# Weight preparation and the first expert choice moved into the score block, x loaded in eight pieces, a 16-bit bias product

### What does this kernel compute?

```python
x = x + attention0(ctx, ctx, layernorm(x), mask, w_out, b_out)   # ... out @ w_out.T + b_out
x = x + ffn0(layernorm(x), router_w, correction_bias, ...)       # choice of experts, below
x = x + attention1(ctx, layernorm(x), ...)
x = x + ffn1(layernorm(x), w_gate, w_up, w_down)                 # 4-bit blocks of 32, below

# ffn0: route
scores = sigmoid(xf @ router_w.T); sb = scores + correction_bias
group_scores = top_k(sb.reshape(S, 4, 4), 2)[0].sum(-1)
# the best 2 of 4 groups stay, the best 4 experts of those are taken
w = scores of the 4; w = w / (w.sum(-1) + 1e-20)

# ffn1: weights
s = max(max(abs(wb), -1) / 7, 1e-12)           # wb: blocks of 32 columns
wq = clip(round(wb / s), -8, 7) * s
```

### What does the change do?

x is loaded in eight pieces, and the statistics are an unrolled list. The three weights of ffn1 are loaded during attention0, and their preparation is spread over the groups of the score block, whose loops are unrolled. The first choice of experts, as a whole before ffn0's pipeline until now, goes to the same block in pieces. The bias of attention0 becomes three 16-bit parts in rows 0, 64 and 96 of one tile, multiplied by 16-bit ones.

```diff
 def load_first(nc, dram, T, bank):
...
-            load_x(0)
-            for k, name in enumerate(("w_gate", "w_up")):
-                sp.dma_start(raw[k][:, :, :].rearrange("p (j r) i -> p j (r i)", j=3), dram[name].rearrange("(j p) c -> p j c", p=P)).then_inc(w_in, 16)
-            sp.dma_start(raw[2][:, :, :].rearrange("p r i -> p (r i)"), dram["w_down"]).then_inc(w_in, 16)
-            load_x(1)
-            load_x(2)
-            load_x(3)
+            q = NB // 8
+            for k in range(8):
+                sp.dma_start(T["x"][:, k * q:(k + 1) * q, :],
+                             dram["x"][k * q:(k + 1) * q].rearrange("b t c -> t b c")).then_inc(x_in[k], 16)
...
-            nc.vector.tensor_copy(T["onerow_f"][:, :], T["ident"][:, 0:1].to_broadcast([P, P]))
-            statistics(0)
-            dve.wait_ge(w_in, 48)
-            for k in range(3):
-                quantise(k)
...
-            for k in range(1, 4):
-                statistics(k)
+            nc.vector.memset(T["ones_b"][:, :], 1.0)
+            dve.wait_ge(first_in, 64)
+            nc.vector.tensor_copy(T["bout_parts"][:, :], bias[:, :]).then_inc(part, 1)
+            dve.wait_ge(part, 1)
+            nc.vector.tensor_tensor(bias[64:P, :], bias[64:P, :], T["bout_parts"][64:P, :], ALU.subtract).then_inc(part, 1)
+            dve.wait_ge(part, 2)
+            nc.vector.tensor_copy(T["bout_parts"][64:P, :], bias[64:P, :]).then_inc(part, 1)
+            dve.wait_ge(part, 3)
+            nc.vector.tensor_tensor(T["bout_parts"][96:P, :], bias[96:P, :], T["bout_parts"][96:P, :], ALU.subtract)
+            for k in range(8):
+                dve.wait_ge(x_in[k], 16)
+                for b in range(k * NB // 8, (k + 1) * NB // 8):
+                    nc.vector.bn_stats(T["x_stats"][:, b, :], T["x"][:, b, :])
...
-            act.dma_start(T["bout_row"][0:1, :], dram["b_out0"].unsqueeze(0)).then_inc(first_in, 16)
+            for k in (0, 64, 96):
+                act.dma_start(bias[k:k + 1, :], dram["b_out0"].unsqueeze(0)).then_inc(first_in, 16)
...
 def attention0(nc, dram, T, bank, later, loaded):
...
+                if i < 3:
+                    to, source = T["f1_raw"][i - 1][:, :, :], dram[("w_gate", "w_up")[i - 1]]
+                    sp.dma_start(to.rearrange("p (j r) i -> p j (r i)", j=3), source.rearrange("(j p) c -> p j c", p=P)).then_inc(loaded, 16)
+                if i == 3:
+                    sp.dma_start(T["f1_raw"][2][:, :, :].rearrange("p r i -> p (r i)"), dram["w_down"]).then_inc(loaded, 16)
                 refill(i)
...
-                pe.matmul(Y, T["onerow_f"][:, :], T["bout_row"][:, :], start=True, stop=False)
+                pe.matmul(Y, T["ones_b"][:, :], T["bout_parts"][:, :], start=True, stop=False)
...
 def ffn0(nc, T, bank):
...
-            best_pairs(slice(0, 8), 0)
-            best_of_groups(0)
-            compare_groups(0)
-            rank_groups(0)
-            drop_groups(0)
-            fourth_expert(0)
-            first_of_equals(0)
-            expert_weights(slice(0, 8), 0)
             pipelined_deep(dve, NG, step)
...
+def score_all(nc, T, bank, xT_all, score, choice):
...
+                if n in (6, 8, 10):
+                    keep_weights(n // 2 - 3)
...
+                if n in (5, 7, 9):
+                    turn_weights((n - 5) // 2)
...
+            for n in range(NG):
                 wait(dve, turned, n - 1)
                 for k in range(4):
+                    nc.vector.tensor_scalar(xn[:, n % 2, k, :], T["x"][:, 4 * n + k, :], T["mean"][:, 4 * n + k, :], T["rstd"][:, 4 * n + k, :],
                                             ALU.subtract, ALU.mult).then_inc(xn_ready, 1)
+                if n in (1, 3, 5):
+                    divide(n // 2)
+                if n in (2, 4, 6):
+                    round_weights(n // 2 - 1)
+                if n == 7:
+                    dve.wait_ge(score_ready, 2)
+                    choice.best_pairs(dve, slice(0, 8), 0)
+                    choice.best_of_groups(dve, 0)
+                if n == 8:
+                    choice.compare_groups(dve, 0)
+                    choice.rank_groups(dve, 0)
+                if n == 9:
+                    choice.drop_groups(dve, 0)
+                if n == 10:
+                    choice.fourth_expert(dve, 0)
+                if n == 11:
+                    low_weights(0)
+                    low_weights(1)
+                if n == 12:
+                    choice.first_of_equals(dve, 0)
+                if n == 13:
+                    choice.expert_weights(dve, slice(0, 8), 0)
```

More of the change, by code:

```diff
@@ L17 @@
+from collections import namedtuple
 from contextlib import ExitStack
@@ L221, in load_first @@
     NB = T["batches"]
-    W = T["ffn1"]
     with ExitStack() as stack:
         core = Core(nc, stack)
[L226 to L231, removed]
+        x_in = [core.sem(f"x_in{k}") for k in range(8)]
         ident_in = core.sem("ident_in")
@@ L234, in load_first @@
         w_out0_in = core.sem("w_out0_in")
+        bias = core.sb("bout_rest", [P, P], F32)
+        part = core.sem("bout_part_done")
         zeroed = core.sem("zeroed")
[L236 to L239, removed]
         block = stack.enter_context(nc.Block())
@@ L261, in _ @@
         def _(dve):
[L262 to L286, removed]
@@ L309, in _ @@
+            for k in range(8):
+                dve.wait_ge(x_in[k], 16)
+                for b in range(k * NB // 8, (k + 1) * NB // 8):
+                    nc.vector.bn_stats(T["x_stats"][:, b, :], T["x"][:, b, :])
         @block.gpsimd
         def _(pool):
-            nc.gpsimd.memset(T["bout_row"][:, :], 0.0).then_inc(zeroed, 1)
+            nc.gpsimd.memset(bias[:, :], 0.0).then_inc(zeroed, 1)
         @block.scalar
@@ L317, in _ @@
             act.wait_ge(zeroed, 1)
-            act.dma_start(T["bout_row"][0:1, :], dram["b_out0"].unsqueeze(0)).then_inc(first_in, 16)
[L319 to L326, removed]
+            for k in (0, 64, 96):
+                act.dma_start(bias[k:k + 1, :], dram["b_out0"].unsqueeze(0)).then_inc(first_in, 16)
+            act.wait_ge(first_in, 64)
 def row_scales(nc, name, jobs):
@@ L779, in _, with expert_choice, groups_of, best_pairs @@
             pipelined_by_four(pe, NB, 3, step)
+ROUTE = 38
+Choice = namedtuple("Choice", "best_pairs best_of_groups compare_groups rank_groups drop_groups fourth_expert first_of_equals expert_weights step above share")
+def expert_choice(nc, T, core, score):
+    BIG = 1e30
+    V = nc.vector
+    wide = [P, 8, 16]
+    biased = core.sb("f0_biased", [P, 8, 16], F32)
+    hi2 = core.sb("f0_pair_max", [P, 32, 2], F32)
+    lo2 = core.sb("f0_pair_min", [P, 32, 2], F32)
+    best = core.sb("f0_best", [P, 32], F32)
+    second = core.sb("f0_second", [P, 32], F32)
+    third = core.sb("f0_third", [P, 32], F32)
+    over = core.sb("f0_over", [P, 8, 4, 4], F32)
+    tie = core.sb("f0_tie", [P, 8, 4, 4], F32)
+    left = core.sb("f0_left", [P, 8, 16], F32)
+    top8 = core.sb("f0_top8", [P, 8, 8], F32)
+    above = core.sb("f0_weight", [P, 8, 16], F32)
+    share = core.sb("f0_share", [P, 8, 1], F32)
+    route_step = core.sem("f0_route_step")
+    def groups_of(at):
+        return at[:, :, :].rearrange("p b (g e) -> p (b g) e", g=4)
+    def best_pairs(dve, at, base):
+        V.tensor_tensor(biased[:, :, :], score[:, at, :], T["router_bias"][:, :].unsqueeze(1).to_broadcast(wide), ALU.add).then_inc(route_step, 1)
+        dve.wait_ge(route_step, base + 1)
+        pairs = biased[:, :, :].rearrange("p b (g e t) -> p (b g) e t", g=4, e=2)
+        V.tensor_tensor(hi2[:, :, :], pairs[:, :, :, 0], pairs[:, :, :, 1], ALU.max).then_inc(route_step, 1)
+        V.tensor_tensor(lo2[:, :, :], pairs[:, :, :, 0], pairs[:, :, :, 1], ALU.min).then_inc(route_step, 1)
+    def best_of_groups(dve, base):
+        dve.wait_ge(route_step, base + 3)
+        V.tensor_tensor(best[:, :], hi2[:, :, 0], hi2[:, :, 1], ALU.max).then_inc(route_step, 1)
+        V.tensor_tensor(second[:, :], hi2[:, :, 0], hi2[:, :, 1], ALU.min).then_inc(route_step, 1)
+        V.tensor_tensor(third[:, :], lo2[:, :, 0], lo2[:, :, 1], ALU.max).then_inc(route_step, 1)
+        dve.wait_ge(route_step, base + 6)
+        V.tensor_tensor(second[:, :], second[:, :], third[:, :], ALU.max).then_inc(route_step, 1)
+        dve.wait_ge(route_step, base + 7)
+        V.tensor_tensor(best[:, :], best[:, :], second[:, :], ALU.add).then_inc(route_step, 1)
+    def compare_groups(dve, base):
+        dve.wait_ge(route_step, base + 8)
+        sums = best[:, :].rearrange("p (b g) -> p b g", g=4)
+        mine = sums.unsqueeze(3).to_broadcast([P, 8, 4, 4])
+        other = sums.unsqueeze(2).to_broadcast([P, 8, 4, 4])
+        V.tensor_tensor(over[:, :, :, :], other, mine, ALU.is_gt).then_inc(route_step, 1)
+        V.tensor_tensor(tie[:, :, :, :], other, mine, ALU.is_equal).then_inc(route_step, 1)
+        dve.wait_ge(route_step, base + 10)
```

(212 more changed lines are left out.)

23 lines of the change are left out of this document (2 added, 21 removed).

### What did one profiled run look like?

How to read it: one execution, slowest core, us unless ns; L and a number is a source line. 1 busy time by engine, 2 the same in 40 slices (tenths; PEclk the granted TensorE clock), 3 DMA queues, 4 the chain that set the end, 5 groups by cost and what they waited for, 6 DMA issues and landing times. The chain is left out here.

```text
span 2431.3 us, 65112 instructions
## 1 busy us (share of the span) xinstructions
PE 2195.1 (90%) x20389; PEld 1816.0 (75%) x20389; DVE 1753.9 (72%) x4319; ACT 1544.0 (64%) x4429; POOL 792.8 (33%) x877
## 2 busy tenths in 40 slices
PE   2999997899979999999999999999999999697707
PEld 1666666788868888888888888888888888575407
DVE  6888886688856666666676666666666667487896
ACT  2777775333326777777777777777777777446955
POOL 2888883000003333333333333333333333340000
PEclk9999997699989999999999999999999999899958
DMA  3221110000000000000000000000000000000004
GB/s 108 77 71 42 43 45 6 0 1 0 0 3 6 5 5 5 5 5 5 5 4 5 5 5 5 5 4 5 5 5 5 5 5 3 4 0 1 0 0 138
DMA packets 77636, 39.34 MB, mean 16 GB/s; under 512 B 15969, under 2 KB 75234, under 8 KB 77586
## 3 DMA queue, kind: packets, MB, share of 16 engines
q1 hardware_dynamic: 77296, 38.66, 5.7%
q10 hardware_dynamic: 290, 0.07, 0.0%
HBM read 30.31 MB, written 8.39 MB: 16 GB/s over the span
## 5 line engine op out<-in xcount | busy, mean ns | idle before, releaser
L1284 POOL TENSOR_TENSOR a_probs<-a_probs,a_rden 128x410 f32<-128x410 f32 x512 | 446.2, 872 | 927.9 <-DVE a_rden L1307 927.9
L1408 ACT ACTIVATE a_probs<-bank,a_negmax 128x205 f32<-128x205 f32 x1024 | 436.8, 437 | 50.1 <-DVE a_negmax L1301 47.3
L1301 DVE TENSOR_REDUCE a_negmax<-bank 128x2 f32<-128x410 f32 x512 | 274.2, 576 | 150.4 <-PE bank L1492 150.3
L1416 ACT COPY a_turned_probs<-bank 128x512 f32<-128x512 f32 x256 | 150.0, 586 | 276.2 <-PE bank L1501 275.9
L1517 PE MATMUL bank<-a_turned_probs,a_v 128*64 128x128 f32 (+1 forms) x4096 | 281.5, 278 | 1.6 <-DVE a_turned_probs L1313 0.8
L1501 PE MATMUL bank<-ident,a_probs 128*128 128x128 f32 (+1 forms) x2048 | 280.1, 280 | 0.0
L1517 PEld LDWEIGHTS bank<-a_turned_probs,a_v 128*64 128x64 f32 (+1 forms) x4096 | 219.8, 136 | 67.0 <-issue 50.1
L1501 PEld LDWEIGHTS bank<-ident,a_probs 128*128 128x128 f32 (+1 forms) x2048 | 221.1, 144 | 27.4 <-issue 0.3
L1408 ACT ACTIVATION_READ_ACCUMULATOR a_probs<-bank,a_negmax 128x1 f32 x1024 | 211.6, 207 | 0.0
L1307 DVE RECIPROCAL a_rden<-a_den 128x2 f32<-128x2 f32 x512 | 84.1, 164 | 152.7 <-ACT a_probs L1408 141.6
L1348 DVE TENSOR_TENSOR a_k_lo<-bank,a_k_hi 128x412 fp32r<-128x412 f32 x256 | 149.5, 584 | 53.6 <-ACT a_k_hi L1441 53.6
(11 more groups left out here) (308 smaller groups left out, 5695.7 us busy)
## 6 DMA issues: line engine op xcount, KB each, us to landing
a_ctx<-in_ctx SPq DMA_DIRECT2D x128, 38.5 KB
a_ctx_by_row<-in_ctx SPq DMA_DIRECT2D x128, 38.5 KB
x_parked<-x SPq DMA_DIRECT2D x64, 64.0 KB, 1.6
x<-x_parked SPq DMA_DIRECT2D x16, 256.0 KB, 2.8
out_x<-x SPq DMA_DIRECT2D x16, 256.0 KB, 2.4
a_mask<-in_mask SPq DMA_DIRECT2D x16, 154.0 KB, 2.5
a_ctx_by_row<-in_ctx SPq DMA_DIRECT2D x64, 26.0 KB
a_ctx_by_row<-in_ctx SPq DMA_DIRECT2D x64, 25.5 KB
```

The source lines that it names most:

```text
L1284: nc.gpsimd.tensor_tensor(probs[:, s % 4, :, :], probs[:, s % 4, :, :], rden[:, 2 * s:2 * s + 2].unsqueeze(2).to_broadcast([P, 2, J]), ALU ...
L1301: nc.vector.tensor_reduce(negmax[:, 2 * d:2 * d + 2, e], two(SCORES[d % 2][e])[:, :, 0:J], AX.X, ALU.max, negate=True).then_inc(max_done, 1)
L1408: x = nc.scalar.activation(probs[:, s % 4, e, :], two(SCORES[s // 2 % 2][e])[:, s % 2, 0:J], ACT.Exp, bias=negmax[:, s, e:e + 1], accum_ou ...
L1416: nc.scalar.copy(turnedP[:, s % 4, :, :, :], TURNED[s % 4][:, :].rearrange("p (k h t) -> p k h t", k=2, h=2)).then_inc(kept_by_act, 1)
```

### What were the times without the change?

| stretch (us) | what | PE busy | DVE busy | ACT busy | POOL busy | granted clock | DMA share |
|---|---|---|---|---|---|---|---|
| 0 to 20 | first loads | 1.80 | 11.60 | 3.18 | 0.41 | 1.00 | 0.88 |
| 20 to 40 | rest of the first block, row scales | 0.90 | 16.02 | 2.10 | 0.00 | 1.00 | 0.00 |
| 60 to 80 | attention0 | 18.83 | 16.68 | 14.66 | 17.47 | 1.00 | 0.20 |
| 46 to 402 | attention0 | 331.21 | 294.64 | 246.71 | 302.60 | 1.00 | 0.19 |
| 410 to 436 | score block | 25.54 | 13.62 | 14.31 | 0.00 | 0.50 | 0.00 |
| 448 to 480 | its end, first choice, start of ffn0 | 20.13 | 25.98 | 10.67 | 1.14 | 0.72 | 0.00 |

### What happened to the run time?

New time over old: 0.9877, so faster.

The changed kernel takes 2403.76 us (2403.64 to 2404.57, four runs) against 2433.82 us: the ratio is 0.9877, 95% interval 0.986 to 0.9894. The span of its profiled execution is 2402.0 us.

A forecast was written before the change was run, and what follows sets the result against it. VectorE was taken to bound the start, TensorE the first attention and, at half clock, the score block. The terms -17 - 10 + 5 - 8 = -30 us gave 2403 us, range 2389 to 2416.

The forecast's parts named there:

- start: weights and loops leave: Start of the kernel, where VectorE sets the end: without weight work and with unrolled statistics, about 17 us gained directly.
- 16-bit bias product: First attention, TensorE: 0.32 us falls to about 0.1 us per product, 64 times 0.2 is 13 us, counted as 10.
- turns of weights in the score block: Score block: nine weight transposes on TensorE, about 4 us, plus perhaps 1 us for overfilled gaps; 5 us lost.
- first choice off the path: Behind the score block: the first choice of experts, 452.31 to 460.43 us, goes from there; 8 us gained.
- untouched stages: Stages outside the four changed places: the forecast's sum has no term for them, 0 us.
- x is in by 17 us and the last statistics end 2 us behind it: Start: x in by about 17 us without 0.6 MB of weights; last eight statistics, 0.23 us each, end at 19 to 21.
- overfilled gaps: Score block: steps that overfill a gap in VectorE's waiting for TensorE cost perhaps 1 us.
- The weight loads moved into the first attention: First attention: the three late loads meet a DMA share of 0.2 to 0.3 and should cost nothing.
- The rival, a fall of the clock in the first attention: First attention: granted clock falls to 0.50 for a fifth of 356 us, costing near 70 us, 2473 us; slower 0.03.

### Why was the prediction right?

The forecast was 2403 us and the time 2403.76 us. Its four terms lay in the right stages with the right signs, and undoing each part showed its mechanism. That the total came within 1 us is luck: the errors of the terms, 2.4 us of gain too much at the start and 2.0 and 2.7 us too little in the first attention and the score block, cancelled with 3.6 us of loss in a stage that it hadn't counted. The main cause of the 30 us: VectorE's serial weight work and looped statistics left the start (14.6 us), the bias product of the first attention became one short pass (12.0 us), and the first choice of experts moved into idle time of VectorE (8.1 us); 2.3 us were paid in the score block and 3.6 us in the last layer.

| step | forecast (us) | stage measured (us) | with that part alone undone or moved |
|---|---|---|---|
| start: weights and loops leave | -17 | -14.6 | weights back: row scales at 31.70 instead of 22.57 |
| 16-bit bias product | -10 | -12.0 | 32-bit product back: stage 10.8 longer |
| turns of weights in the score block | +5 | +2.3 | weights out of it: block 41.16 instead of 43.46 |
| first choice off the path | -8 | -8.1 | choice back: 8.1 stand behind the block again |
| untouched stages | 0 | +3.1 | one VectorE instruction more: last stage 327.67 instead of 330.54 |

- The start. The step "x is in by 17 us and the last statistics end 2 us behind it" was mis-sized. The transfers did end near 17 us, but they weren't the limit: the statistics began only at 9.80 us, since VectorE first waited until 8.65 us for three small bias loads (0.5 KB each) and split the bias, a wait that the forecast left out. From there 64 statistics at 0.195 us (it had reckoned with 0.23 us) set the end, 22.3 us. With the splitting of the bias moved behind the statistics they began at 5.04 us and followed the pieces of x as forecast; the row scales came at 20.73 us. The 14.6 us themselves are 10.0 us of weight work (12.05 to 22.08 us before) and 6.9 us by which the 64 statistics are shorter as a list (in loops 4.6 + 14.8 us, from 7.45 and from 22.08 us to the weights and to the end of the block, against 12.5 us), less 2.3 us of later start (9.80 against 7.45 us). With the weights put back into the first block, the 48 statistics behind them started at 22.03 us and took 9.4 us as a list, where the loops had taken 14.8 us from 22.08 us.
- The bias product. Right in kind: TensorE is the fullest engine of that stage (busy 331 of 356 us before), and the distance from the bias product to the next fell from 0.32 to 0.07 us. The product behind it then took 0.28 us until its successor, 0.23 us before, so TensorE saves 0.20 us a batch; 64 batches give 12.8 us and the stage got 12.0 us shorter. Little of it was eaten by other waits; the forecast had reckoned with 13 us and set 3 us of it aside for them. With the 32-bit product put back alone the stage took 10.8 us more; the other 1.2 us are not accounted for. The Trainium skill ("TensorE: Matmul & The Clock Gate", section "Weight-path perf modes") says that weights of 128 columns load faster when they aren't 32-bit. The trace agrees: the two weight loads of the 32-bit product took 188 ns each, the one of the 16-bit product 95 ns.
- The score block. TensorE at half clock (granted clock 0.50) set its pace, as forecast, and VectorE's gaps took the weight work and the choice: taking the choice out left the block at 43.47 us against 43.46 us. The nine weight transposes were put at about 4 us on TensorE, without a working, and overfilled gaps at 1 us. That was too much: three transposes moved TensorE's stream by 0.67 us, nine by 2.0 us, and the block with everything in it is 2.3 us longer.
- The first choice. 8.1 us, as forecast from the time between its first operation and the weighting that waited for its end. With the choice put back ahead of ffn0's pipeline alone, 8.1 us stood behind the score block again.
- The weight loads moved into the first attention were expected to be free. With them put back into the first block the stage took 355.47 us against 356.64 us, 0.4 us below the lowest of the kernels that have the loads there (355.83 to 356.88 us): a cost of up to about 1 us is not ruled out.
- The rival, a fall of the clock in the first attention, didn't happen: the granted clock is 1.00 from 32 to 371 us.
- Not foreseen: 3.6 us lost in the last layer, which the change doesn't touch. There a VectorE subtraction and a GpSimd product meet in most steps; the one that starts second takes 1.29 to 1.56 us instead of 0.68 us (VectorE), or about 1.5 us instead of 1.04 us (GpSimd). In the changed kernel VectorE lost this race in every second step from the fifth on, five times instead of once, and each pair of steps with such a loss took about 1 us longer. In the trace with one more VectorE instruction ahead of the stage VectorE had the lead again, and the stage took 327.67 instead of 330.54 us; with four more it took 325.89 us. What made VectorE late in the first place stays open; each kernel was traced once. The Trainium skill ("SBUF — State Buffer", section "Who interferes with whom") says that a VectorE instruction with two inputs in SBUF and a GpSimd instruction that reads SBUF exclude each other, and that the order of issue decides which one blocks. The trace agrees, with the durations just named.

### What carries over to other kernels?

Price work that moves into another stage by the engine that sets that stage's pace: some 17 us of VectorE work in its gaps cost at most 0.3 us, nine turns on TensorE 2.0 us. When a change takes the limit away at the start of a kernel, look which small load the next engine waits for first; three loads of 0.5 KB and what hung on them held 64 statistics back from 5.04 to 9.80 us. Compare kernels stage by stage: putting the weights back cost the total 1.8 us only, because an untouched stage, the last, took 5.0 us less in that trace.

### What did the runs show that was not expected?

- Two engines that meet in each step of a loop can fall into one of two patterns. The last stage took 325.5 to 327.7 us in six of the kernels and 330.5 to 331.0 us in two, and a kernel with one instruction of under 0.2 us more showed the other pattern. One trace of each kernel doesn't tell whether the instruction or the execution made the difference.
- The same VectorE statistic took 0.30 us on average in loops of four (19.4 us for 64; in the fastest stretch 2.77 us for 12) and 0.195 us in a straight list, back to back.
- The three bias loads were issued at 1.9 to 2.9 us and had landed at 8.65 us, in the first stream of x; in five other kernels with these loads VectorE went on at 7.75 to 8.69 us.
